# The next round's big scores ahead of three of four value projections, in a two-layer transformer kernel

### What is the reference?

```python
x = _layernorm(x + _L0_attn_ref(x, wq, wk, wv, wo))
x = _layernorm(x + _L0_ffn_ref(x, weight_q, weight_scale, bias))
x = _layernorm(x + _L1_attn_ref(x, Wqkv_w, Wqkv_b, Wo_w, Wo_b, ghost))
x = _layernorm(x + _L1_ffn_ref(x, w1_w, w1_s, w2_w, w2_s, h1_w, h1_s, h2_w, h2_s, w3_w, w3_s))
...
def _L1_attn_ref(inputs, Wqkv_w, Wqkv_b, Wo_w, Wo_b, ghost):
    QKV = inputs @ Wqkv_w.T + Wqkv_b
    ...
    scores = jnp.einsum('bhqd,bhkd->bhqk', Q, K) / math.sqrt(HEAD_DIM)
    scores = scores + mask[None, None]
    m = jnp.max(scores, axis=-1, keepdims=True)
    z = jnp.exp(scores - m)
    S = z / (jnp.sum(z, axis=-1, keepdims=True) + ghost.reshape(1, -1, 1, 1))
    A = jnp.einsum('bhqk,bhkd->bhqd', S, V)
```

### Which lines change?

In rounds 0 and 1 of the second attention (`SECOND_LAG` is 2) the big scores of the next round are issued after the first of the four value tiles. VectorE's removal of the next round's first head follows them. ScalarE's exponentials of this round's second big head move behind the evictions of the weights and of the first value tile; VectorE's two removals of little scores keep their place ahead of the weights'. The other three value tiles come behind. Rounds 1 and 2 leave out what the round before has done (`ahead`). From round 2 on the rest of the order is as it was.

```diff
-        steps += [("s2", n, BIG)] + items + values[0] + [("s2", n, LITTLE)] + values[1]
-        steps += [("neg2", n, BIG, 0)] + [("rest",) + s[1:] for s in items if s[0] == "held"] + [("neg2", n, BIG, 1)]
-        steps += [("exp2", n, BIG, e) for e in range(2)] + [("neg2", n, LITTLE, e) for e in range(2)]
-        steps += [("norm2h", m)] if m >= 0 else []
-        steps += [("now", "qkw2", (n + 2,), "AD", [other])] if n + 2 < PAIRS else []
-        steps += [("now",) + s[1:4] + ([bank],) for s, bank in zip(turn, places)]
+        ahead = 0 < n <= SECOND_LAG
+        qkw2 = [("now", "qkw2", (n + 2,), "AD", [other])] if n + 2 < PAIRS else []
+        now = [("now",) + s[1:4] + ([bank],) for s, bank in zip(turn, places)]
+        steps += [] if ahead else [("s2", n, BIG)]
+        steps += items + values[0] + [("s2", n, LITTLE)] + values[1]
+        steps += [] if ahead else [("neg2", n, BIG, 0)]
+        steps += [("rest",) + s[1:] for s in items if s[0] == "held"] + [("neg2", n, BIG, 1), ("exp2", n, BIG, 0)]
+        if n < SECOND_LAG:
+            steps += [("neg2", n, LITTLE, e) for e in range(2)] + qkw2 + now[:1]
+            steps += [("s2", n + 1, BIG), ("neg2", n + 1, BIG, 0), ("exp2", n, BIG, 1)] + now[1:]
+        else:
+            steps += [("exp2", n, BIG, 1)] + [("neg2", n, LITTLE, e) for e in range(2)] + [("norm2h", m)] + qkw2 + now
         steps += [("exp2", n, LITTLE, e) for e in range(2)]
         steps += [("hi2", n - 1)] if n else []
```

### What did one profiled run look like?

The page is one execution under the profiler, slowest core; times in us unless marked ns, Lnnn a source line. Parts: engine busy times, 40 slices in busy tenths (PEclk is TensorE's granted clock), DMA queues, the critical chain, the costliest instruction groups (busy, mean ns, idle before and its releaser), DMA issues.

```text
span 411.1 us, 10396 instructions; the slowest of 8 cores (403.0 to 411.1 us)
## 1 busy us (share of the span) xinstructions
PE 319.9 (78%) x3825; PEld 257.6 (63%) x3825; DVE 292.5 (71%) x757; ACT 290.4 (71%) x430; POOL 232.5 (57%) x202
## 2 busy tenths in 40 slices
PE   2768798888889888887869991268779999878693
PEld 1545476666667666676649981145557777768693
DVE  0476899888888888889764657665558888744732
ACT  2278889899898999899982124355669899963432
POOL 3007578797887998899992030201557888860000
PEclk9969899999999999999997997557889999989699
DMA  5432789999999999999999610052666999890000
GB/s 154 97 65 59 162 155 218 209 167 221 185 206 207 209 195 213 229 191 195 229 216 244 185 53 0 1 185 95 104 153 78 182 179 180 183 180 2 2 0 13
DMA packets 215409, 59.62 MB, mean 145 GB/s; under 512 B 204736, under 2 KB 213824, under 8 KB 215360
## 3 DMA queue, kind: packets, MB, share of 16 engines
q1 hardware_dynamic: 215360, 58.96, 75.4%
HBM read 8.49 MB, written 0.13 MB: 21 GB/s over the span
## 4 chain that ended last, share of the span: by engine, by line
PE 45%; DVE 17%; ACT 14%; DMA 9%; issue 8%; POOL 5%; DVEq 0%; SPq 0%; POOLq 0%; ACTq 0%
DMA pT_job<-hl_job 7%; PE big L831 6%; PE small L670 4%; POOL hl_job L629 4%; ACT p_job L1030 4%; PE big L676 3%; PE small L761 3%; PE big L884 3%; PE small L672 3%; PE small L671 3%; PE av L838 3%; DVE p_job L1163 3%; PE av L839 2%; ACT k_hi L945 2%; DVE q_lo L1076 2%
## 5 line engine op out<-in xcount | busy, mean ns | idle before, releaser
L629 POOL TENSOR_TENSOR hl_job<-p_job,hl_job 128x128 f16<-128x128 f32 (+7 forms) x128 | 160.2, 1291 | 32.8 <-DVE hl_job L1289 18.7
L1030 ACT ACTIVATE p_job<-p_job,neg_max 128x128 f32<-128x128 f32 (+7 forms) x128 | 92.1, 763 | 0.8 <-DVE neg_max L1163 0.8
L644 POOL TENSOR_TENSOR hl_two<-probs,hl_two 128x1024 f16<-128x1024 f32 (+1 forms) x32 | 52.8, 1654 | 35.7 <-ACT probs L1040 34.2
L1163 DVE CUSTOM_DVE_ANT_0 p_job<-big,mask 128x1024 f32<-128x1024 f32 (+3 forms) x64 | 64.7, 1019 | 9.9 <-PE big L831 9.2
L1028 ACT ACTIVATE hl_job<-p_job,neg_max 128x1024 f16<-128x1024 f32 (+3 forms) x64 | 62.9, 983 | 9.1 <-DVE neg_max L1163 6.0
L838 PE MATMUL av<-v_all,pT_job 128*128 128x65 f16 x576 | 60.6, 195 | 10.5 <-DMA pT_job<-hl_job 10.5
L838 PEld LDWEIGHTS av<-v_all,pT_job 128*128 128x128 f16 x576 | 53.1, 97 | 23.7 <-issue 22.0
L839 PE MATMUL av<-v_all,pT_job 128*128 128x64 f16 x576 | 60.3, 196 | 0.0
L840 PE MATMUL av<-v_all,pT_job 128*128 128x65 f16 x576 | 60.1, 194 | 0.0
L840 PEld LDWEIGHTS av<-v_all,pT_job 128*128 128x128 f16 x576 | 53.9, 100 | 0.0
L839 PEld LDWEIGHTS av<-v_all,pT_job 128*128 128x128 f16 x576 | 53.8, 98 | 0.1
(11 more groups left out here) (337 smaller groups left out, 881.9 us busy)
## 6 DMA issues: line engine op xcount, KB each, us to landing
h_nat<-in_L_ffn_h_w SPq DMA_DIRECT2D x2, 1024.0 KB, 9.5
pT_job<-hl_job SPq DMA_TRANSPOSE x64, 4.7
w_qk<-in_L_attn_Wqkv_w SPq DMA_DIRECT2D x2, 512.0 KB, 6.1
w_nat<-in_L_ffn_w_w SPq DMA_DIRECT2D x3, 256.0 KB, 5.8
x_tok<-in_x SPq DMA_DIRECT2D x2, 256.0 KB, 4.7
w_qk<-in_L_attn_wq SPq DMA_DIRECT2D x8, 64.0 KB, 3.6
w_qk<-in_L_attn_wk SPq DMA_DIRECT2D x8, 64.0 KB, 4.0
w_vo<-in_L_attn_wv SPq DMA_DIRECT2D x1, 512.0 KB, 7.2
```

Source lines behind the costliest of these rows:

```text
L629: nc.gpsimd.tensor_tensor(hl_of(n, e)[:, WIDTH + columns.start:WIDTH + columns.stop], p_of(n, e)[:, columns], hl_of(n, e)[:, columns], ALU ...
L644: nc.gpsimd.tensor_tensor(part_of(n, size, e, 1), probs_of(n, size, e), part_of(n, size, e, 0), ALU.subtract).then_inc(pl_done, 1)
L1030: nc.scalar.activation(place, place, ACT.Exp, scale=-1.0, bias=bias).then_inc(exp_done, 1)
L1163: nc.vector.tensor_tensor_reduce(out=p_of(n, e)[:, columns], in0=(big, small)[size][e][:, 0:keys], in1=mask[:, S - keys:S], scale=-SCALE, ...
```

### How long did it take before?

| what | before |
|---|---|
| median of 3 runs (lowest, highest) | 412.55 us (410.79, 413.52) |
| the profiled execution: its time | 412.93 us |
| its span on the slowest core, 5 | 411.1 us |
| spans of the eight cores | 403.0 to 411.1 us |
| TensorE busy, share of the span | 319.9 us, 78% |
| VectorE | 292.5 us, 71% |
| ScalarE | 290.4 us, 71% |
| GpSimd | 232.5 us, 57% |
| mean granted clock of TensorE, core 5 | 0.919 |

### What was predicted before the run?

The first two rounds of the second attention were taken as bound by a chain through TensorE and ScalarE. 4.4 + 3.4 - 2.4 = 5.4 us at best, 4.5 with some clock loss staying: 412.55 to 408.0 us, range 405.5 to 411.5.

### Did it help?

The edit saved 1.2% of the run time.

| what | before | after |
|---|---|---|
| median of 20 runs each, taken side by side | 414.13 us | 409.69 us |
| ratio, with its 95% interval | | 0.9875 (0.9848 to 0.9902) |
| from the first round's little scores to the last round's, per core | 69.0 to 70.6 us | 64.9 to 65.0 us |
| the profiled execution: its time | 412.93 us | 412.76 us |
| its slowest core's span | 411.1 us | 410.9 us |

The kernel is 1.25% faster, within 1.0 to 1.5%. On the 412.55 us known before the prediction that is 407.4 us. The medians count all executions and the ratio only undisturbed ones, and the profiled execution of after was a disturbed one, whose cores 4 and 5 came late to the second attention, so its span is not compared, only stretches inside it.

What follows compares the result with a forecast made beforehand.

Steps and rivals of the forecast that it cites:

- The wait: First two rounds of the second attention: TensorE's 2.20 us idle for the turned weights' bank, 4.4 us in all, goes.
- The clock: After each such wait TensorE runs below full clock; most of the 3.4 us of missing full-speed time goes too.
- What comes back: Next keys, in the last two projections' banks, wait for both evictions of each: 1.2 us a round, 2.4 in all.
- The sum: Whole gain: 4.4 + 3.4 - 2.4 = 5.4 us at best; 4.5 us with a part of the clock loss staying.
- Later rounds: Rounds after the first two keep their pace, so nothing takes the 4.5 us gain away again.
- The way to the slower side: Idle before keys lowers clock, late exponentials delay value evictions; rounds grow 1.5 us, to 414 us; slower by over 1%: 0.08.
- fill the gap: After the first value projection: the next big scores, some 1.6 us, occupy TensorE until the weights' bank should be free.

### Why was the prediction right?

The main cause of the measured outcome: in the first two rounds of the second attention TensorE no longer idles 2.2 us a round for the bank of the turned weights, since ScalarE empties it ahead of its last two big exponentials, and it therefore no longer falls below full clock there: the granted clock of such a round was 0.88 wherever it fell before, and is 1.00 on every core after. Moving those evictions alone, with the big scores left where they were, took the stretch from the first to the last round's little scores from 69.0 to 70.6 us down to 64.6 us; the full change gives 65.0 us.

- *The wait.* The prediction read 4.4 us of idle for the weights' bank and said that all of it goes. It does: after the change no such wait is left in either round.
- *The clock.* It read 3.4 us of missing full-speed time and expected most of it back. Repeating the big scores as idle work in the wait, with nothing moved, brought back 3.1 us (70.6 to 67.5) on the three cores that had run below full clock in both rounds and 1.5 us (69.0 to 67.5) on the five that had done so in the second only. The size was right for the slowest core, whose rows it used, and twice too large for most others. The Trainium skill, "TensorE: Matmul & The Clock Gate", section "What's actually happening", says that the lower clock is the default state and activity releases it; these traces agree: with matmuls in the gap, or with the gap cut to 0.7 us, the granted clock was 1.00 in both rounds on all eight cores, and with the gap of 2.2 us left empty it was 0.88 in 11 of 16 rounds.
- *What comes back.* It estimated 1.2 us a round for keys that wait for the value tiles in their banks. The new order without its clock effect is worth 2.5 us (67.5 us with idle work in the gap at full clock, 65.0 us with the change), against 4.4 us of idle removed, so 1.9 us came back, 0.95 us a round; 0.70 us of each shows as TensorE's wait for VectorE to empty the value tile.
- *The sum.* It expected 4.5 us, 5.4 us at best. Measured inside the stretch: 4.1 us on five cores, 5.6 us on three; by the ratio 5.2 us (4.0 to 6.3). 408.0 us was forecast, and 0.9875 of 412.55 us is 407.4 us. With the terms as measured, the three cores have 4.4 + 3.1 - 1.9 = 5.6 us and the five have 4.4 + 1.5 - 1.9 = 4.0 us. That the forecast lies so close is in part luck: it allowed for too much coming back and counted a clock loss in both rounds that most cores had in one, and these two errors pull in opposite directions.
- *Later rounds.* It said that they keep their pace and nothing takes the gain away: the third round takes 9.18 us before and after, and the time from the last round's little scores to the end moved by 0.3 us on average.
- *The way to the slower side.* It feared that new idle at the keys would lower the clock again and that the late exponentials would hold up the evictions of the value tiles. The idle came, 0.70 us a round, but the clock stayed at 1.00; and in the first round ScalarE began to empty the second value tile at 294.65 us, within 0.1 us of the end of that tile's last matmul.
- *Where it was off.* It said that the next big scores "fill the gap" and made that part of how the gain arises. The runs showed that they are not needed. With the evictions alone moved, 1.5 us of the 4.4 us of idle stayed, the clock held, and the stretch was 0.4 us shorter than with both. With the scores alone moved it was 66.3 to 66.5 us: also most of the gain, since 1.6 us of work fills most of a 2.2 us wait and the clock held. The two halves stand in for each other, and moving the scores costs about 1 us a round at the keys: alone it took 1.6 us of the wait away each round and made the round only 0.6 us shorter than it is at full clock.

### What carries over to other kernels?

When an engine waits for a bank, look at what the engine that should empty it does at that moment. If that is longer work which nobody needs yet, as here the second head's exponentials of 2.1 us ahead of an eviction of 0.36 us, swap the two; here that was cheaper than finding work to fill the gap. Measured at full clock, the swap alone was worth 2.9 us (67.5 to 64.6) and the filling alone 1.1 us (67.5 to 66.4), because the work moved into one gap opened another of 0.7 us a round where it had stood. And an idle TensorE can cost more than the idle, here 1.56 us more in a round that lost the clock: price the stretch after it at its granted clock, on several cores, since cores differ in it.

### What did the runs show of the hardware?

The same idle of 2.2 us in the same chain cost the clock in one place and not in the other. Before the change every core ran below full clock for a part of round 1, but only cores 2, 5 and 6 did so in round 0, which took 12.41 us on core 0 and 13.97 us on core 5. Why the other five kept full clock there is not shown.

A shorter idle of 1.4 us ahead of the little scores of both rounds is in every kernel here. Where matmuls stood in the gap after the first value tile, or where that gap was 0.7 us, the granted clock was nevertheless 1.00 in both rounds on every core, and the time from the first to the last round's little scores agrees within 0.2 us over all eight.

Twelve matmuls a round whose results nobody reads, in two rounds, made the kernel faster, 0.9915 (0.9853 to 0.9977) of the time before, by the clock that they kept up.
